# Own sums and sums behind in one transpose each, stored as two pieces one group apart

**Profiler page.** One profiled execution on the slowest core, in us unless ns is written; L12 is line 12 of the kernel. 1 busy time (PEld: TensorE's weight loads), 2 busy tenths in 40 slices (PEclk: granted clock), 3 DMA queues, 4 the chain that ended last, 5 costly groups with the idle time before them and its releaser, 6 DMA issues.

```text
span 2355.2 us, 37393 instructions
## 1 busy us (share of the span) xinstructions
PE 1411.7 (60%) x6684; PEld 747.9 (32%) x6684; DVE 1252.7 (53%) x3272; ACT 1144.8 (49%) x2648; POOL 1757.2 (75%) x1776
## 2 busy tenths in 40 slices
PE   5660000027877877767877787768999999940000
PEld 2220000014444444433434444335555555520000
DVE  9992000014444444435565565545666666658777
ACT  0001110015555555545555555545666666668888
POOL 7777777777777777757777777757777777757776
PEclk9995555569999999989999999999999999975555
DMA  4228994233333333323333333324444444435555
GB/s 106 53 51 208 238 248 98 53 65 76 74 74 75 75 72 75 75 58 74 74 74 73 74 74 73 73 60 87 105 103 107 100 106 106 106 100 155 155 154 140
DMA packets 468771, 232.33 MB, mean 99 GB/s; under 512 B 361063, under 2 KB 425068, under 8 KB 468750
## 3 DMA queue, kind: packets, MB, share of 16 engines
q0 software_dynamic: 56448, 64.74, 17.2%
q1 hardware_dynamic: 298528, 78.68, 14.6%
q10 hardware_dynamic: 113774, 88.68, 11.8%
HBM read 140.53 MB, written 90.42 MB: 98 GB/s over the span
## 4 chain that ended last, share of the span: by engine, by line
POOL 44%; issue 27%; PE 16%; DMA 10%; DVE 2%; POOLq 0%; DVEq 0%; SPq 0%; ACT 0%; ACTq 0%
POOL rows L410 42%; PE hidden_ps L563 6%; DMA rows<-edge_rows,idx 5%; PE value_ps L516 4%; PE back_ps L544 2%; PE back_ps L539 2%; POOL rows L427 2%; DMA rows<-x_in,idx 2%; PE feat_ps L503 2%; DMA idx<-dst_row 2%; DVE hidden L864 1%; DVE hidden L884 1%; POOLq L253 0%; DMA idx<-start_of 0%; DVEq L864 0%
## 5 line engine op out<-in xcount | busy, mean ns | idle before, releaser
L410 POOL DMA_INDIRECT rows<-edge_rows,idx x784 | 782.9, 999 | 267.0 <-issue 232.2
L563 PE MATMUL hidden_ps<-feat,w_sb 128*128 128x512 f32 x1176 | 617.8, 650 | 12.6 <-ACT feat L631 3.6
L503 PE MATMUL feat_ps<-ident,rows 128*128 128x128 f32 x1176 | 188.2, 283 | 549.6 <-DMA rows<-xi_rows 316.4
L410 POOL DMA_INDIRECT rows<-node_table,idx x392 | 405.0, 1033 | 119.4 <-issue 119.4
L410 POOL DMA_INDIRECT rows<-x_in,idx x392 | 376.9, 962 | 121.7 <-issue 116.1
L655 ACT ACTIVATE hidden<-hidden_ps,b_sb 128x512 f32<-128x512 f32 x588 | 393.7, 686 | 98.9 <-PE hidden_ps L563 92.3
L639 ACT ACTIVATE value<-value_ps,b_sb 64x256 f32<-64x256 f32 x588 | 276.0, 469 | 337.2 <-PE value_ps L516 333.0
L503 PEld LDWEIGHTS feat_ps<-ident,rows 128*128 128x128 f32 x1176 | 131.9, 142 | 765.2 <-issue 553.7
L631 ACT ACTIVATE feat<-feat_ps 64x512 f32<-64x512 f32 (+1 forms) x294 | 174.5, 594 | 383.8 <-PE feat_ps L503 378.7
L516 PE MATMUL value_ps<-hidden,w_sb 128*64 128x256 f32 x2352 | 335.7, 408 | 0.9 <-ACT hidden L655 0.6
L563 PEld LDWEIGHTS hidden_ps<-feat,w_sb 128*128 128x128 f32 x1176 | 213.0, 202 | 296.8 <-issue 212.0
(11 more groups left out here) (85 smaller groups left out, 1430.1 us busy)
## 6 DMA issues: line engine op xcount, KB each, us to landing
edge_rows<-made_all ACTq DMA_DIRECT2D x196, 128.0 KB
rows<-edge_rows SPq DMA_DIRECT2D x196, 128.0 KB
edge_rows<-made_all ACTq DMA_DIRECT2D x98, 256.0 KB
rows<-edge_rows,idx POOLq DMA_INDIRECT x980
node_table<-xt ACTq DMA_DIRECT2D x98, 132.0 KB, 4.7
xt<-x_in ACTq DMA_DIRECT2D x98, 128.0 KB, 4.0
xi_rows<-rows SPq DMA_DIRECT2D x98, 128.0 KB, 2.3
rows<-xi_rows SPq DMA_DIRECT2D x98, 128.0 KB
```

What stands on the lines that cost most here:

```text
L410: pool.indirect_dma_start(out=places(k, t), out_offset=None, in_=table, in_offset=bass.IndirectOffsetOnAxis(ap=idx[k][:, t:t + 1], axis=0) ...
L503: last = pe.transpose(feat_ps[k % 2][:, t:G:T], rows[k][:, t, 0:2 * D], ident[:, :])
L563: pe.matmul(hidden_ps[b][:, h, :], w1_sb[:, l, h * P:(h + 1) * P], feat[b][:, :], start=True, stop=True).then_inc(hidden_made, 1)
```

**Starting point.**

| | us |
|---|---|
| median of 3 runs | 2369.69 |
| lowest and highest | 2359.55, 2370.09 |
| profiled execution, its time | 2356.92 |
| profiled execution, its span | 2355.2 |
| GpSimd busy | 1757.2 (75%) |
| TensorE busy, matmuls | 1411.7 (60%) |
| VectorE busy | 1252.7 (53%) |
| ScalarE busy | 1144.8 (49%) |

**Computes.**

```python
def _edge_conv(x, src, dst, w1, bb1, w2, bb2):
    xi = x[dst]
    xj = x[src]
    m = jnp.concatenate([xi, xj - xi], axis=-1)
    h = jax.nn.relu(m @ w1 + bb1) @ w2 + bb2
    agg = jax.ops.segment_sum(h, dst, num_segments=N)
    cnt = jax.ops.segment_sum(jnp.ones((dst.shape[0],), h.dtype), dst, num_segments=N)
    return agg / jnp.maximum(cnt, 1.0)[:, None]

for l in range(3):
    x = _edge_conv(x, src, dst, W1[l], b1[l], W2[l], b2[l])
    if l < 2:
        x = jax.nn.relu(x)
out = _layernorm(x_in + x, axis=-1)
```

**Patch.** In the last layer, step g of the way back to rows turns all 128 partitions of `sums` of that step at once: four 128 x 128 transposes, where eight of 64 partitions each were used. The own sums in it belong to group g, the sums behind to group g - 1. They are copied together to `made` and stored as two pieces of 512 x 64 numbers, to different groups of `edge_rows[2]`, so that there are two stores a step, each of 256-byte pieces, where one store of 2048 bytes a partition was used. One more step (g = 98) brings the sums behind of the last group. The way back runs two steps behind the gathers, where it ran three. The loop on ScalarE starts after two rounds, not one.

```diff
-                        if l < L - 1 and exists(g):
+                        if has_step(l, g):
+                            wide = P if l == L - 1 else D + 1
                             wait(pe, rows_made, at + g)
                             pe.wait_ge(summed, at + g + 1)
                             for t in range(T):
-                                last = pe.transpose(back_ps[:, t, 0:D + 1], sums[k % 2][0:D + 1, 1 + t:G + 1:T],
-                                                    ident[0:D + 1, 0:D + 1])
+                                last = pe.transpose(back_ps[:, t, 0:wide], sums[k % 2][0:wide, 1 + t:G + 1:T],
+                                                    ident[0:wide, 0:wide])
                             last.then_inc(back, 1)
-                        g = n - 3
-                        if l == L - 1 and exists(g):
-                            b = (k - 3) % 2
-                            wait(pe, rows_made, at + g)
-                            wait_alone(pe, summed, at + g + 1)
-                            for t in range(T):
-                                last = pe.transpose(back_ps[:, t, 0:D], sums[b][0:D, 1 + t:G + 1:T], ident[0:D, 0:D])
-                            last.then_inc(half_back, 1)
-                            wait_alone(pe, half_back, g + 1)
-                            wait_alone(pe, summed, at + g + 2)
-                            for t in range(T):
-                                last = pe.transpose(back_ps[:, t, D:2 * D], sums[1 - b][D:P, 1 + t:G + 1:T], ident[D:P, D:P])
-                            last.then_inc(back, 1)
...
-                    lag = 2 if l < L - 1 else 3
-                    g, s = n - lag, slot_of(k, lag)
-                    if l == L - 1 and exists(g):
-                        wait(act, made_stored[s], 16 * (l * uses(s) + slot_uses(i, k, lag)))
+                    g, s = n - 2, slot_of(k, 2)
+                    if l == L - 1 and has_step(l, g):
+                        wait(act, made_stored[s], 16 * (l * uses(s) + slot_uses(i, k, 2)))
+                        wait(act, behind_stored[s], 16 * (slot_uses(i, k, 2) - (s == 0)))
                         act.wait_ge(back, at + g + 1)
                         act.activation(made[s][:, :], back_ps[:, :, :].rearrange("p t d -> p (t d)"), ACT.Copy)\
                             .then_inc(rows_made, 1)
...
-                                      made[s][:, 0:T * width]).then_inc(made_stored[s], 16)
-                over_groups(act, stages, lag=2 if l < L - 1 else 3)
+                                      made[s][:, 0:T * D]).then_inc(made_stored[s], 16)
+                    if l == L - 1 and exists(g):
+                        act.dma_start(by_group(edge_rows[l])[bass.ds(g, 1), :, :]
+                                      .rearrange("a p (t d) -> p (a t) d", t=T)[:, :, 0:D],
+                                      made[s].rearrange("p (t d) -> p t d", t=T)[:, :, 0:D]).then_inc(made_stored[s], 16)
+                    if l == L - 1 and has_step(l, g) and exists(g - 1):
+                        act.dma_start(by_group(edge_rows[l])[bass.ds(g - 1, 1), :, :]
+                                      .rearrange("a p (t d) -> p (a t) d", t=T)[:, :, D:2 * D],
+                                      made[s].rearrange("p (t d) -> p t d", t=T)[:, :, D:2 * D]).then_inc(behind_stored[s], 16)
+                over_groups(act, stages, lag=2 if l < L - 1 else 3, first=1 if l < L - 1 else 2)
...
-                        dve.wait_ge(back, at + m - (2 if last else 1))
+                        dve.wait_ge(back, at + m - 1)
...
+                        if start:
+                            dve.memset(sums[b][D:P, 0:G + 1], 0.0).then_inc(carried, 1)
...
-                            dve.memset(sums[b][D:P, G:G + 1], 0.0).then_inc(carried, 1)
```

More of the change, by code:

```diff
@@ L74, in uses, with behind_uses @@
     return -(-(NG - k) // SLOTS)
+def behind_uses(k):
+    return sum(1 for m in range(1, NG + 1) if m % SLOTS == k)
 def program(nc, x, src, dst, dst_next, dst_prev, dst_line, dst_line_back, w1, b1, w2, b2, out):
@@ L215, in program @@
         summed = sem("summed")
-        half_back = sem("half_back")
         back = sem("back")
@@ L220, in program @@
         made_stored = sems("made_stored", SLOTS)
+        behind_stored = sems("behind_stored", SLOTS)
         behind_row_in = sem("behind_row_in")
@@ L245, in exists, with has_step @@
             return not isinstance(n, int) or 0 <= n < NG
+        def has_step(l, n):
+            return exists(n) or (l == L - 1 and isinstance(n, int) and n == NG)
         def over_groups(eng, step, lag=0, first=1, size=SLOTS):
@@ L376, in load_and_store @@
                     s = (k - STORE_LAG) % SLOTS
-                    sp.wait_ge(rows_made, L * NG + n - STORE_LAG + 1)
+                    sp.wait_ge(rows_made, L * NG + 1 + n - STORE_LAG + 1)
                     sp.dma_start(by_group(out)[bass.ds(n - STORE_LAG, 1), :, :].rearrange("a p n -> p (a n)"),
@@ L446, in ready @@
                             pool.wait_ge(made_stored[j], 16 * uses(j) * (l + 1))
+                            if l == L - 1:
+                                pool.wait_ge(behind_stored[j], 16 * behind_uses(j))
                 return ready
@@ L656, in stages @@
                                            bias=b1_sb[:, l * HH + h:l * HH + h + 1]).then_inc(hidden_kept, 1)
-                    if exists(g):
-                        width = edge_rows[l].shape[1]
+                    if has_step(l, g):
                         act.wait_ge(rows_made, at + g + 1)
+                    if l < L - 1 and exists(g):
                         act.dma_start(by_group(edge_rows[l])[bass.ds(place_of(l, g), 1), :, :].rearrange("a p n -> p (a n)"),
-                                      made[s][:, 0:T * width]).then_inc(made_stored[s], 16)
-                over_groups(act, stages, lag=2 if l < L - 1 else 3)
+                                      made[s][:, 0:T * D]).then_inc(made_stored[s], 16)
[8 more added lines that the diff above has]
+                over_groups(act, stages, lag=2 if l < L - 1 else 3, first=1 if l < L - 1 else 2)
             def norm(i, k):
```

**Outcome.** Run time went up by 1.2%.

The changed kernel takes 2396.56 us (median of 4 runs, 2392.64 to 2400.21) against 2369.89 us of the kernel before beside it (4 runs, 2359.55 to 2371.44). The ratio is 1.0122, with a 95% interval of 1.0089 to 1.0154: slower, by about 27 us. The profiled execution has a span of 2390.9 us against 2355.2 us.

A forecast was written before the change was run, and what follows sets the result against it. GpSimd's gathers were taken to bound the last layer, at 495 us for 392. About 6 us less waiting for indices against up to 2 us more tail gave about -4 us: 2366 us, range 2352 to 2387 us.

The forecast's parts named there:

- GpSimd paces the layer and TensorE's saving turns idle: Last layer: GpSimd's gathers fill 458 of 460 us; nearly all of TensorE's 0.97 us a group (95 us) turns idle.
- the gathers keep their price: Last layer's gathers on line 410 stay at 1.262 us each, 5.05 us a group, 495 us for 392 gathers.
- the strongest way to slower: Small stores slow last layer's gathers from 0.957 to 1.034 us: 30 us more, 2400 us; slower by over 0.5%: 0.17.
- The small terms: Last layer: shorter index waits about -6 us, longer tail 1 to 2 us; ScalarE has room for its added issue.
- the 6 us that shorter waits for indices were to bring: Last layer: gathers wait 5.5 us in the window for indices; earlier index loads could save about 6 us a layer.
- The end of the layer: Tail before the next stage: last store in 512 pieces of 256 bytes, one more transpose-and-copy step, 1 to 2 us longer.
- ScalarE's issue: Last layer's stores: one issue of 0.34 us becomes two, estimated at 0.56 us; ScalarE has room for it.

**Why the prediction was wrong.**

**The cause of the measured outcome.** In the last layer GpSimd sets the pace, with four indirect gathers of about 0.944 us a group and 0.30 us between them. A gather that starts 0.1 to 1.0 us into VectorE's scan of the sums, an instruction that reads two tensors from SBUF, is held: it ends 0.74 to 0.76 us behind the scan's end, and takes up to 1.94 us. In the profiled execution before the change 11 of 369 gathers were held, in that after it 65 of 349; the mean went from 0.957 to 1.043 us, which is 34 us over the layer's 392 gathers. Between the medians the kernel lost 27 us, from 2369.89 to 2396.56 us. Leaving the scan out of the changed kernel took it to 2366.15 us, with the kernel before at 2366.36 us beside it. The change brought the meetings about through the very thing that it saved: with six transposes a group put back as dead work, 1.05 us of TensorE with the wait ahead of them, the changed kernel took 2366.43 us.

**That GpSimd paces the layer and TensorE's saving turns idle: right.** In a window of 460 us TensorE's matmuls waited 100.3 us for gathered rows, 2.2 us before. The second half of the transposes did go, and none of it was seen at the end: with the scan left out as well, the kernel took what the kernel before took.

**That the gathers keep their price: the step that failed.** The prediction took "1.262 us a gather, 5.05 us a group" as a constant and let TensorE's freed time end in idling. The gathers took 5.39 us a group after the change ((357.9 + 104.5) / 343 x 4), and the price depends on where the scans fall among them. That the length of TensorE's list decides this is shown by the added transposes. How it does so is argued from the timelines. While TensorE was as slow as the gathers, it drove the scans at its own pace; a held gather moved GpSimd back but not the scans, so the next group met less. Once TensorE waits for every group's rows, the scans follow the landing of the rows: a held gather delays rows and scan alike, nothing keeps the two apart, and in the changed kernel the gathers met the scan at every point from 0.10 to 1.02 us into it. The added transposes made the scans come evenly, 5.04 to 5.12 us apart where it was 4.35 to 6.72, but also put them later behind the turning of the rows, by 4.5 us where it was 3.3; a later scan alone was not tried.

**That the strongest way to slower was gathers at the other layer's price, 1.034 us, with the kernel at 2400 us: the size came out, the reason given for it was wrong.** Gathers went to 1.043 us and the kernel to 2396.56 us. The prediction laid it to the small stores. Small stores in the kernel before cost nothing that the times show (2367.81 against 2366.36 us), and with whole-row stores in the changed kernel the loss stayed (2392.68 us, 1.0099 of the kernel before, against 1.0122 with the small ones). The other layer's gathers are longer because they meet that layer's scan of the sums: 65 of 348 of them, each ending 0.74 to 0.76 us behind a scan that reads two tensors from SBUF. That the two layers came out so nearly alike is in part luck, as the share of held gathers depends on how scans and gathers fall. That 1.034 against 0.957 stood on the page as an unexplained difference of one instruction between two layers, and 0.17 was too small a chance for what it pointed to.

**The small terms.** Of the 6 us that shorter waits for indices were to bring, hardly any came: the waits of the gathers fell from 5.5 to 4.0 us in the window. The end of the layer, expected to be 1 to 2 us longer, wasn't: from the start of the last gather to the first gather of the next stage it took 19.1 us before and 18.2 us after. ScalarE's issue went as forecast, two of 0.55 us each; the kernel before with two such issues a group took 2367.81 us, so ScalarE had room for them.

**What to carry to other kernels.**

Where gathers issued by GpSimd set the pace, look at the spread of their durations, not the mean: a median of 0.944 us with a few of 1.1 to 1.9 us means that something holds them, and laying the ends of the long ones beside the ends of VectorE's instructions with two SBUF inputs shows what. Speeding up an engine that runs level with the pacing one can cost time, if it was what kept two others apart; ask what will set the phase of the other engines once it idles. The thing to remove is then the meeting (a scan that takes one of its two tensors from PSUM, as line 793 of the kernel before does, held none of the 91 gathers that started 0.05 to 1.0 us into it), not time on the engine in between.

**What the runs showed of the hardware.**

An indirect gather of GpSimd that starts 0.1 to 1.0 us into a VectorE scan with two inputs in SBUF isn't slowed in proportion but held: it ends 0.74 to 0.77 us behind the scan. That is so in all cases of over 1.0 us in the last layer of the five kernels with that scan: 11 in the kernel before, 65 in the changed one, 64 with its whole rows stored at once, 30 in the kernel before with two stores, and 24 with six transposes added. A scan that starts beside an earlier gather keeps its 1.28 to 1.29 us, and the gather its 0.94 to 0.96 us. A scalar_tensor_tensor with two SBUF inputs does the same in the kernel without the scan, where 38 gathers end 0.81 to 0.83 us behind one; in the other kernels no gather of the last layer started inside one. What a gather reads or writes in that time isn't shown by any run here; the Trainium skill, in "DMA: Bandwidth & Descriptors", section "SWDGE vs HWDGE vs iDMA", states that the descriptor rings which GpSimd writes for its DMAs lie in SBUF.

```profile
L833 DVE TENSOR_TENSOR_SCAN sums<-same_run,sums,value 128x512 f32<-128x512 f32 x90 | 116.1, 1290 | 147.2 <-ACT value L639 147.2
```

```profile
L838 DVE TENSOR_TENSOR_SCAN sums<-same_run,sums,value 128x512 f32<-128x512 f32 x85 | 109.3, 1286 | 100.5 <-ACT value L634 100.5
```

These rows, from the groups between 1620 and 2080 us, show the scan at 1.290 us in the mean in the kernel before and at 1.286 us in the changed one: VectorE doesn't pay for the meetings, GpSimd does.
